# Signs turned by a transposing DMA, a new order of all engines by tile form, and a gate series in halves, in a gated-memory and routed-spline kernel

## The chip, the cores and the metric

One core of a Trainium2 chip. The time is that of one execution on the device in microseconds (us), the median of several runs; a profiled execution gives the trace. The engines are TensorE (PE in the rows; PEld is its weight load), VectorE (DVE), ScalarE (ACT), GpSimd (POOL) and SyncE (SP), which issues most DMAs.

## The reference

For x of 2 x 4096 tokens by 1024, cut to what matters:

```python
shift = silu(causal_conv4(x))                      # per channel
r, k  = split(shift @ in_proj_w.T)                 # 64 each
u     = sigmoid(x @ w0.T @ w1.T + b1) * x
mg    = shift @ mem_gate_w.T + mem_gate_b
sel, tau = softplus(mg[..., :64]), sigmoid(mg[..., 64:])
k     = k / norm(k) * sel ** tau;  g = -sel * tau
S     = exp(g)[:, None] * S + k[:, None] * u[None] # per token, S is 64 x 1024
y     = layernorm(x + SCALE * r @ S + shift * residual_weight)
# second part: every token picks one of 64 tiles and a spline on its 16 columns
xn    = layernorm(y) * gamma + beta
s     = sign(xn)
tile  = argmax over the 8 tiles of the best of 8 clusters of s @ tile_signatures.T
u     = (xn[its 16 columns] - tile_min) / (tile_max - tile_min)   # over all tokens of the tile
out   = layernorm(y + scatter(spline(u, tile)))
```

Only the signs of xn go into the choice of the tile.

## The kernel before

Tokens are worked on in 32 groups of 256, each of two chunks of 128. Phase 1 has one program per engine. A function `step(g, p)` lists what the engine does in one step, on groups in different stages (`of(s)` is the group s steps behind), and the order within a step is written out by hand. `pipeline` runs the first steps one by one, then a loop over pairs of groups; the last groups (the drain) are written out after it. Semaphores tie the engines together: `wait(eng, e, k)` waits until event `e` of group k is set, `after` and `ends` on TensorE do the same for the readers of a PSUM tile.

For one group the work runs as follows. SyncE loads x (`load`, L383). TensorE turns it into channel layout (`fill`, L483) and ScalarE copies that out (L829). The convolution is one tap on ScalarE (`tap0`, L866) and three rounds on VectorE (`conv_round`, L1211, four calls for each half of the channels). ScalarE takes silu (L875). TensorE makes the projections (`projection`, L600, in tiles of 128 rows by 64 columns), the low-rank gate (`t_blocks` L513, `gate_product` L525), and VectorE multiplies the gate on (`gate`, L1225). From the projection come softplus and sigmoid in logarithms: ScalarE's exponentials and logarithms (L902 to L990), VectorE's `gates_ratio` (L1263) and the atanh series `gates_atanh` (L1268 to L1273), and the running sum of g by a scan (`sum_decay`, L1304). GpSimd makes the differences of that sum (L1576 to L1579), ScalarE their exponential (`level_exp`, L990), VectorE the scaled keys and reads (L1364, L1355), TensorE the scores (L545, L548), VectorE masks them (`masked`, L1235), GpSimd assembles them (L368). TensorE sums products, residual and reads of the state into PSUM `OB` (L562, L564, L578) and makes the new states (`states`, L586; `decay` on VectorE, L1249).

Then comes the part of the second layer. ScalarE copies y out (`y_out`, L856), GpSimd makes the mean (L1616), ScalarE the squares (L882), GpSimd the statistics (ten small operations, L1594 to L1603) and four copies for phase 2 (L1609). VectorE writes `yn`, the normalised y (`normed`, L1371). TensorE turns it in 16 transposes (`y_turned`, L493), and ScalarE takes the sign with gamma and beta as scale and bias per channel in eight calls (`signs`, L893). TensorE multiplies the signs with the tiles' signatures (`keys`, L503), VectorE takes the best key (L1378 to L1391), and GpSimd fetches the chosen 16 columns by indirect DMA (`gather`, L1628, L1631). SyncE stores y (L391, L392) and spreads the reads in another layout (`spread`, L399).

ScalarE works with two function tables, one for exponentials and logarithms and one for silu and tanh; each change of table is an instruction of its own (L819). After the loop VectorE takes the extremes of each tile over all tokens in seven batches (`extremes`, ends in `EXT_ENDS`). Phase 2, a block of its own, loads y back, evaluates the splines, normalises and writes out.

## Time and profile before

| | |
|---|---|
| median of 3 runs | 1232.66 us (1232.28 to 1232.77) |
| span of the profiled execution | 1230.0 us |
| TensorE busy | 1084.2 us, 88% |
| VectorE busy | 1091.6 us, 89% |
| ScalarE busy | 936.7 us, 76% |
| GpSimd busy | 840.5 us, 68% |
| granted TensorE clock, mean over the span | 0.928 |

The span runs from the first to the last instruction of the profiled execution; it has no other time of its own, and its span lies 2.7 us under the median of the runs. The shares are averages over phases that differ: the loop over the groups up to about 1000 us, the drain to 1087 us and phase 2 to the end. So the stretches are read apart.

### The profile page before, as it was taken

To read this page: it belongs to the slowest core of one execution; us is meant where nothing else is said; L and a number is where in the kernel's file an instruction comes from. 1 tells how busy PE (TensorE), PEld (TensorE's weight loads), DVE (VectorE), ACT (ScalarE), POOL (GpSimd) and SP (SyncE) were. 2 spreads that over 40 slices of the span, in tenths; PEclk is the share of its full clock that TensorE was granted. 3 is DMA by queue.
4 is the path that set the end of the run, shared out by engine and by line. 5 is a ranking of instruction groups with operands and counts; after the bars stand their busy time and mean duration, and the time that the engine had idled before them with its cause. 6 is when DMAs were issued, how large, how long until landed. Compare 5 with 4: busy or idle time off the path is not lost. (4 is left out here: it accounts for less than half of the span.)

```text
span 1230.0 us, 31439 instructions
## 1 busy us (share of the span) xinstructions
PE 1084.2 (88%) x9273; PEld 721.2 (59%) x9278; DVE 1091.6 (89%) x2549; ACT 936.7 (76%) x1804; POOL 840.5 (68%) x1647
## 2 busy tenths in 40 slices
PE   7789999999999999999999999999999997744410
PEld 5556666666666666666666666766666664421000
DVE  5798999999999999999999999999999998988864
ACT  5668888888888888888888888888888875525863
POOL 3236777777777777777777777777777775635675
PEclk9899999999999999999999999999999997766555
DMA  5112223322322223333332232232323222969999
GB/s 150 40 71 96 99 97 110 109 108 108 108 100 96 98 106 108 108 108 108 108 108 108 108 108 108 108 108 108 108 108 108 108 75 75 388 245 353 415 419 383
DMA packets 63651, 174.89 MB, mean 142 GB/s; under 512 B 11435, under 2 KB 22643, under 8 KB 63606
## 3 DMA queue, kind: packets, MB, share of 16 engines
q1 hardware_dynamic: 52118, 149.33, 32.7%
q10 hardware_dynamic: 5984, 23.07, 4.6%
q0 software_dynamic: 5504, 1.94, 1.0%
q8 instruction: 21, 0.34, 0.1%
q14 instruction: 24, 0.20, 0.0%
HBM read 69.06 MB, written 101.04 MB: 138 GB/s over the span
## 5 line engine op out<-in xcount | busy, mean ns | idle before, releaser
L1211 DVE SCALAR_TENSOR_TENSOR acc<-xT_all,cw_sb,acc 128x256 f32<-128x256 f32 x768 | 325.1, 489 | 0.7 <-ACT acc L866 0.7
L368 POOL TENSOR_TENSOR AT<-AT,Wm 128x128 f32<-128x128 f32 x210 | 126.0, 600 | 81.7 <-DVE AT L1237 67.6
L1576 POOL TENSOR_TENSOR X<-bb 128x64 f32<-128x64 f32 x224 | 117.6, 530 | 56.0 <-DVE bb L1304 48.1
L525 PE MATMUL WKB<-w_sb,tS 128*128 128x512 f32 x256 | 139.6, 627 | 8.7 <-ACT tS L836 4.3
L513 PE MATMUL PR<-xT_all,w_sb 128*128 128x256 f32 x512 | 139.1, 395 | 0.2 <-issue 0.2
L866 ACT ACTIVATE acc<-xT_all,cb_sb,cw_sb 128x256 f32<-128x256 f32 x256 | 132.3, 592 | 0.3 <-DVE xT_all L1197 0.3
L600 PEld LDWEIGHTS PR<-shT,w_mg_sb 128*64 128x64 f32 x2048 | 110.9, 137 | 26.9 <-issue 26.9
L600 PE MATMUL PR<-shT,w_mg_sb 128*64 128x128 f32 x2048 | 126.4, 276 | 0.0
L1628 POOL DMA_INDIRECT gsl<-y_ring,gix x64 | 79.8, 1247 | 65.0 <-DVE gix L1391 54.9
L562 PE MATMUL OB<-th_all,AT 128*128 128x512 f32 x256 | 123.9, 606 | 0.0
L893 ACT ACTIVATE sg<-TS,bet,gam 128x256 f16<-128x256 f32 x244 | 122.9, 557 | 0.7 <-PE TS L493 0.6
L600 PE MATMUL PR<-shT,w_rk_sb 128*64 128x128 f32 x2048 | 122.7, 273 | 0.0
L513 PEld LDWEIGHTS PR<-xT_all,w_sb 128*128 128x128 f32 x512 | 88.3, 192 | 56.7 <-issue 49.1
L829 ACT ACTIVATE xT_all<-TS 128x512 f32<-128x512 f32 x128 | 76.2, 596 | 57.8 <-PE TS L483 49.8
L600 PEld LDWEIGHTS PR<-shT,w_rk_sb 128*64 128x64 f32 x2048 | 114.0, 137 | 0.0
L882 ACT ACTIVATE sq<-y_all,nm 128x1024 bf16<-128x1024 f32 x64 | 73.7, 1151 | 50.3 <-POOL nm L1616 48.0
L1219 DVE SCALAR_TENSOR_TENSOR zT_all<-shT,rw_sb,xT_all 128x256 f32<-128x256 f32 x256 | 106.5, 476 | 0.0
L1631 POOL DMA_INDIRECT gbs<-gb_table,gix x64 | 91.0, 1421 | 21.1 <-issue 21.1
L483 PE MATMUL TS<-ident,xin_all 128*128 128x128 f32 x512 | 81.0, 282 | 13.4 <-POOL prior L1544 6.2
L819 ACT ACT_TABLE_LOAD x66 | 84.7, 1283 | 3.4 <-POOL ident L1522 2.3
L1225 DVE SCALAR_TENSOR_TENSOR th_all<-th_all,xin_all 128x1024 f32<-128x1024 f32 x64 | 80.8, 1262 | 0.0
L483 PEld LDWEIGHTS TS<-ident,xin_all 128*128 128x128 f32 x512 | 61.8, 143 | 32.0 <-issue 17.4
(273 smaller groups left out, 2680.6 us busy)
## 6 DMA issues: line engine op xcount, KB each, us to landing
xin_all<-in_x SPq DMA_DIRECT2D x32, 1024.0 KB, 4.9
y_ring<-y_all SPq DMA_DIRECT2D x32, 1024.0 KB, 4.2
y_scratch<-y_all SPq DMA_DIRECT2D x32, 1024.0 KB, 6.4
own<-y_scratch SPq DMA_DIRECT2D x5, 2048.0 KB, 17.7
rows<-y_scratch SPq DMA_DIRECT2D x4, 2048.0 KB, 13.5
out<-rows ACTq DMA_DIRECT2D x8, 1024.0 KB, 18.0
out<-own ACTq DMA_DIRECT2D x6, 1024.0 KB, 19.2
RX<-RE SPq DMA_DIRECT2D x128, 32.2 KB
```

What stands on the lines that cost most here:

```text
L368: q.tensor_tensor(late, late, Wm[:, :, l, :].rearrange("p c (n h) -> p c n h", h=h), ALU.add)\
L483: i = pe.transpose(TX[:, (blk % 2) * T + c * P:(blk % 2) * T + (c + 1) * P], xin[b][:, c, blk * P:(blk + 1) * P], ident[:])
L513: i = pe.matmul(PR[:, 0:T], w0_sb[:, blk, :], xT[b][:, blk, HIST:HIST + T], start=(blk == 0), stop=(blk == NB - 1))
L525: pe.matmul(WK[h][:], tS[b][:, chunk_cols(c)], w1_sb[:, half_cols(h)], start=True, stop=False)
L562: pe.matmul(OB[:, half_cols(h)], AT[:, c, :], th[b][c][:, half_cols(h)], start=(c == 0), stop=False)
L600: i = pe.matmul(PR[chunk_rows(c), (at + n) * CH:(at + n + 1) * CH], w[:, blk, n * M:(n + 1) * M], shT[:, blk, chunk_cols(c)], start=(opens ...
L866: nc.scalar.activation(acc[:, blk, :], xT[b][:, blk, 0:T], ACT.Identity, scale=cw_sb[:, blk, 0:1], bias=cb_sb[:, blk:blk + 1]).then_inc(e_ ...
L893: nc.scalar.activation(sg[:, blk, :], at[:, (blk % 2) * T:(blk % 2 + 1) * T], ACT.Sign, scale=gam[:, blk:blk + 1], bias=bet[:, blk:blk + 1 ...
L1211: v.scalar_tensor_tensor(acc[:, blk, :], xT[b][:, blk, i:i + T], cw_sb[:, blk, i:i + 1], acc[:, blk, :], ALU.mult, ALU.add).then_inc(e_con ...
L1219: v.scalar_tensor_tensor(zT[b][:, blk, :], shT[:, blk, :], rw_sb[:, blk:blk + 1], xT[b][:, blk, HIST:HIST + T], ALU.mult, ALU.add).then_in ...
L1576: q.tensor_tensor(x_late, b_late, ref, ALU.subtract)
L1631: q.indirect_dma_start(gbs[b][:, c, :], None, gb_table, bass.IndirectOffsetOnAxis(ap=gix[b][:, 0, c:c + 1], axis=0))\
```

## The change

Six things change together.

1. VectorE no longer normalises. `differed` writes threshold times a statistic minus y, where the threshold is -beta/gamma per channel, in token layout; ScalarE takes the sign of mean minus that (two calls of 128x1024 instead of eight of 128x256), also in token layout and in f16. The sign of gamma goes into the signatures `w_key`, now one per block of channels.
2. The turn from token to channel layout is done by two transposing DMAs per group on SyncE's queue (`signs_turned`) instead of 16 transposes of TensorE.
3. The step's order is new on all engines. TensorE's calls are sorted so that those of one tile form stand together. ScalarE loads four tables per step instead of two.
4. The ratio and the atanh series work on halves of 128x128.
5. The statistics have seven operations instead of ten, two copies instead of four; two results are written where phase 2 reads them.
6. Slope signs and spline tables are made on GpSimd at the start instead of on VectorE; the thresholds are made at the start and spread over the partitions by way of DRAM. The drain has a new order, and the batches of the extremes other sizes.

```diff
-    EXT_ENDS = (4, 8, 34, 44, 52, 60, 64)
+    EXT_ENDS = (8, 16, 32, 48, 56, 62, 64)
...
+                def signs_turned(c, k, b):
+                    wait(sp, e_sg[c], k)
+                    earlier(sp, e_key, k, 1)
+                    sp.sem_inc(e_turn.sem, 1)
+                    sp.dma_start_transpose(out=sg[:, :, chunk_cols(c)], in_=sgnT[:, c, :]).then_inc(d_sg[c], 16)
...
+                    if live(g, 5):
+                        store(*of(5))
+                        signs_turned(0, *of(5))
+                        signs_turned(1, *of(5))
+                    if live(g, 3):
+                        spread(*of(3))
                     if live(g, 0) and not (isinstance(g, int) and g - (0) < 2):
                         load(*of(0))
...
                 def keys(k, b):
 
-                    done(pe, e_sg[3], k)
...
+                    for c in range(CPG):
+                        pe.wait_ge(d_sg[c], (k + 1) * 16)
...
-                def signs(f, k, b):
...
-                    wait(act, e_ytr[f], k)
...
-                    at = turned(f, k)
-                    for blk in (2 * f, 2 * f + 1):
-                        nc.scalar.activation(sg[:, blk, :], at[:, (blk % 2) * T:(blk % 2 + 1) * T], ACT.Sign,
-                                             scale=gam[:, blk:blk + 1], bias=bet[:, blk:blk + 1]).then_inc(e_sg[f].sem, 1)
+                def signs(c, k, b):
+
+                    wait(act, e_dif[c], k)
+                    wait(act, e_nm[c], k)
+                    if not first(k):
+                        act.wait_ge(d_sg[c], k * 16)
+                    nc.scalar.activation(sgnT[:, c, :], dif[c][:], ACT.Sign, scale=-1.0, bias=nm[b][:, c:c + 1])\
+                        .then_inc(e_sg[c].sem, 1)
...
                 def gates_atanh(k, b):
 
                     wait(dve, e_gl, k)
-                    v.tensor_scalar(grw[:], gl[:], ATANH[4], None, ALU.mult).then_inc(e_gq.sem, 1)
+                    for n in range(2):
+                        v.tensor_scalar(grw[:, n, :], gl[:, n, :], ATANH[4], None, ALU.mult).then_inc(e_gq.sem, 1)
                     for j in (3, 2, 1):
-                        wait(dve, e_gq, k, 3 - j)
-                        v.scalar_tensor_tensor(grw[:], grw[:], ATANH[j], gl[:], ALU.add, ALU.mult).then_inc(e_gq.sem, 1)
...
+                        for n in range(2):
+                            wait(dve, e_gq, k, 2 * (3 - j) + n)
+                            v.scalar_tensor_tensor(grw[:, n, :], grw[:, n, :], ATANH[j], gl[:, n, :], ALU.add, ALU.mult)\
+                                .then_inc(e_gq.sem, 1)
...
-                def normed(c, k, b):
-
-                    done(dve, e_st, k)
-                    earlier(dve, e_ytr[3], k, 1)
-                    v.tensor_scalar(yn[c][:], y[b][:, c, :], nm[b][:, c:c + 1], st[:, 5, c:c + 1],
-                                    ALU.add, ALU.mult).then_inc(e_yn[c].sem, 1)
+                def differed(c, k, b):
...
+                    wait(dve, e_st, k, 5)
+                    wait(dve, e_sq[c], k)
+                    earlier(dve, e_sg[c], k, 1)
+                    v.scalar_tensor_tensor(dif[c][:], thr[:], st[:, 3, c:c + 1], y[b][:, c, :], ALU.mult, ALU.subtract)\
+                        .then_inc(e_dif[c].sem, 1)
...
+                    r1, r12 = at_group(r1_all, k, CPG), at_group(r12_all, k, CPG)
...
+                    then(q.tensor_tensor(r12, st[:, 2, :], minus_half[:], ALU.pow))
...
+                    then(q.tensor_tensor(st[:, 3, :], st[:, 2, :], r12, ALU.mult))
...
+                    then(q.tensor_tensor(r1, st[:, 1, :], minus_half[:], ALU.pow))
```

TensorE's queue before, inside a step, from the third turn of y (L493) to the keys (L503): L578 are the reads of out, L525 and L526 the low-rank gate's product.

```order
L493 MATMUL TS<-ident,yn 128x128 x4
...
L578 MATMUL OB<-S,RX 128x512 x2
L525 MATMUL WKB<-w_sb,tS 128x512
L526 MATMUL WKB<-b_split,ones_bf 128x512
...
L493 MATMUL TS<-ident,yn 128x128 x4
L525 MATMUL WKB<-w_sb,tS 128x512
L526 MATMUL WKB<-b_split,ones_bf 128x512
L578 MATMUL OB<-S,RX 128x512 x2
...
L500 MATMUL TS<-prior,ones_bf 128x128
L503 MATMUL TS<-w_key,sg 128x8 x16
```

TensorE's queue in the change, from the keys (L537, L540) through the second products of out (L600, L602), a turn of x (L527) and the last gate product (L562, L563) to the reads (L617) and the next group's projections (L642).

```order
L537 MATMUL TS<-prior,ones_bf 128x128
L540 MATMUL TS<-w_key,sg 128x8 x16
L600 MATMUL OB<-th_all,AT 128x512 x2
L602 MATMUL OB<-ident,zT_all 128x128 x8
L527 MATMUL TS<-ident,xin_all 128x128 x4
L562 MATMUL WKB<-w_sb,tS 128x512
L563 MATMUL WKB<-b_split,ones_bf 128x512
L617 MATMUL OB<-S,RX 128x512 x2
...
L642 MATMUL PR<-shT,w_rk_sb 64x128 x16
L642 MATMUL PR<-shT,w_mg_sb 64x128 x16
```

The turns L493 between other forms are gone; the reads (64 rows) and the projections (64 columns) now stand one behind the other.

VectorE's queue before, from the masked products (L1235) through the normalised y (L1371) and the ratio (L1263) to the series (L1268 to L1273) and the decay of the state (L1249).

```order
L1235 TENSOR_TENSOR Wm<-TS,mask 128x448
L1237 TENSOR_SCALAR AT<-ident,TS 128x128
L1371 TENSOR_SCALAR yn<-y_all,nm,st 128x1024
L1263 TENSOR_TENSOR gw<-grw,ge 128x256
L1371 TENSOR_SCALAR yn<-y_all,nm,st 128x1024
L1268 TENSOR_SCALAR grw<-gl 128x256
L1271 SCALAR_TENSOR_TENSOR grw<-grw,gl 128x256 x3
L1273 SCALAR_TENSOR_TENSOR grw<-grw,gw 128x256
L1249 SCALAR_TENSOR_TENSOR S<-S,RX,WKB 128x512
```

VectorE's queue in the change at the same place: L1473 is `differed`, L1357 the ratio, L1304 a conv round of the group behind, L1363 to L1371 the series, L1377 and L1384 what follows it.

```order
L1328 TENSOR_TENSOR Wm<-TS,mask 128x448
L1330 TENSOR_SCALAR AT<-ident,TS 128x128
L1349 TENSOR_SCALAR nl<-WKB 128x128
L1473 SCALAR_TENSOR_TENSOR dif<-thr,st,y_all 128x1024 x2
L1357 TENSOR_TENSOR gw<-grw,ge 128x128 x2
L1304 SCALAR_TENSOR_TENSOR acc<-xT_all,cw_sb,acc 128x256 x4
L1363 TENSOR_SCALAR grw<-gl 128x128 x2
L1367 SCALAR_TENSOR_TENSOR grw<-grw,gl 128x128 x6
L1371 SCALAR_TENSOR_TENSOR grw<-grw,gw 128x128 x2
L1377 SCALAR_TENSOR_TENSOR xs<-xs,grw 128x128
L1384 SCALAR_TENSOR_TENSOR sel<-xs,grw 128x128
```

The two calls on y now stand together ahead of the ratio, a conv round stands between ratio and series, and the series has ten calls.

ScalarE's queue before, round the level exponential (L990): L893 the signs, L856 the copy of y, L844 tanh, L875 silu, L829 a copy of x.

```order
L983 ACTIVATE E<-bb,lkeep 128x128
...
L856 ACTIVATE y_all,ysum<-OB 128x1024
...
L893 ACTIVATE sg<-TS,bet,gam 128x256 x2
L976 ACTIVATE nl<-nl,ln_fix 128x128
L990 ACTIVATE E<-X 128x1024
L819 ACT_TABLE_LOAD
L844 ACTIVATE th_all<-WKB 128x512
...
L875 ACTIVATE shT<-acc 128x1024
...
L829 ACTIVATE xT_all<-TS 128x2x256
```

ScalarE's queue in the change at the same place: L862 the table loads, L1032 the level exponential, L926 the squares, L887 tanh, L918 silu, L872 a copy of x.

```order
L862 ACT_TABLE_LOAD
...
L1025 ACTIVATE E<-bb,lkeep 128x128
L1018 ACTIVATE nl<-nl,ln_fix 128x128
L1032 ACTIVATE E<-X 128x1024
...
L926 ACTIVATE dif,ssm<-y_all,nm 128x1024
L862 ACT_TABLE_LOAD
L887 ACTIVATE th_all<-WKB 128x512
...
L918 ACTIVATE shT<-acc 128x1024
L887 ACTIVATE th_all<-WKB 128x512
...
L872 ACTIVATE xT_all<-TS 128x2x256
```

A table load now stands on either side of the exponentials and the squares; the signs are no longer here but later in the step.

SyncE's queue in the change, one step: L394 and L395 the stores, L401 the transposing DMAs, L408 the spread, ahead of them (L386) the load of the step before.

```order
L386 DMA xin_all<-in_x 128x2x1024
...
L394 DMA y_ring<-y_all 128x2x1024
...
L395 DMA y_scratch<-y_all 128x2x1024
...
L401 DMA_TRANSPOSE sg<-sgnT 128x8x128 x2
...
L408 DMA RX<-RE 64x129 x4
```

The transposing DMAs stand behind the store of their group and ahead of the spread and the next load; before, the spread stood directly behind the stores.

## Rows read from the trace of the kernel before

**Rows 1.** The page's busy time of each engine, share of the span, instructions.

```profile
PE 1084.2 (88%) x9273; PEld 721.2 (59%) x9278; DVE 1091.6 (89%) x2549; ACT 936.7 (76%) x1804; POOL 840.5 (68%) x1647
```

**Rows 2.** Busy time of each engine by stretch (TensorE clock, DMA share, GB/s last).

```profile
500.00:600.00 100.00, 100.00 (x909) 69.30 (x908) 92.97 (x213) 83.42 (x169) 75.81 (x145) 1.00 0.31 112
...
1088.00:1180.00 92.00, 43.40 (x194) 9.45 (x196) 79.48 (x270) 50.84 (x43) 47.41 (x81) 0.56 0.98 382
```

**Rows 3.** The waits inside the loop, 200 to 900 us (total, times, longest).

```profile
DVE Wm L1235 <- PE TS L548: 42.1, 22, 2.0
```

**Rows 4.** Start and duration on VectorE: two scans, the last of the extremes.

```profile
107.51 0.42 DVE L1304 TENSOR_TENSOR_SCAN bb<-ones,gn 128x128 f32<-128x128 f32 x1
...
995.17 0.42 DVE L1304 TENSOR_TENSOR_SCAN bb<-ones,gn 128x128 f32<-128x128 f32 x1
...
1086.37 0.29 DVE L1192 TENSOR_TENSOR ext<-ext,ext_n 128x128 f32<-128x128 f32 x1
```

**Rows 5.** TensorE in order of time in one period of the loop.

```profile
511.93 1.03 PE L513 MATMUL PR<-xT_all,w_sb 128*128 128x256 f32 x4
512.80 0.60 PE L483 MATMUL TS<-ident,xin_all 128*128 128x128 f32 x4
513.23 1.03 PE L513 MATMUL PR<-xT_all,w_sb 128*128 128x256 f32 x4
514.19 1.08 PE L586 MATMUL WKB<-th_all,keT_sb 128*64 128x512 f32 x4
```

**Rows 6.** VectorE in order of time in one period of the loop.

```profile
506.66 1.21 DVE L1225 SCALAR_TENSOR_TENSOR th_all<-th_all,xin_all 128x1024 f32<-128x1024 f32 x1
507.80 1.66 DVE L1219 SCALAR_TENSOR_TENSOR zT_all<-shT,rw_sb,xT_all 128x256 f32<-128x256 f32 x4
...
513.05 0.80 DVE L1371 TENSOR_SCALAR yn<-y_all,nm,st 128x1024 f32<-128x1024 f32 x1
...
515.25 0.54 DVE L1268 TENSOR_SCALAR grw<-gl 128x256 f32<-128x256 f32 x1
...
518.17 0.73 DVE L1249 SCALAR_TENSOR_TENSOR S<-S,RX,WKB 128x512 f32<-128x512 f32 x1
518.83 0.28 DVE L1278 SCALAR_TENSOR_TENSOR xs<-xs,grw 128x128 f32<-128x128 f32 x1
519.03 0.32 DVE L1285 SCALAR_TENSOR_TENSOR sel<-xs,grw 128x128 f32<-128x128 f32 x1
```

**Rows 7.** VectorE in order of time near the start.

```profile
35.61 0.29 DVE L1268 TENSOR_SCALAR grw<-gl 128x256 f32<-128x256 f32 x1 [0.51 <-ACT gl L953]
```

**Rows 8.** Groups of ScalarE's instructions in the loop (busy, mean).

```profile
L893 ACT ACTIVATE sg<-TS,bet,gam 128x256 f16<-128x256 f32 x178 | 89.7, 557 | 0.0
...
L819 ACT ACT_TABLE_LOAD x44 | 56.5, 1283 | 0.8
...
L882 ACT ACTIVATE sq<-y_all,nm 128x1024 bf16<-128x1024 f32 x44 | 50.6, 1151 | 33.5 <-POOL nm L1616 33.5
```

**Rows 9.** GpSimd in order of time: the first and last differences of one group.

```profile
520.38 0.88 POOL L1576 TENSOR_TENSOR X<-bb 128x64 f32<-128x64 f32 x2 [0.43 <-DVE bb L1304]
...
525.97 0.58 POOL L1579 TENSOR_TENSOR X<-bb 128x128 f32<-128x128 f32 x1
```

**Rows 10.** DMA queues and issues (KB each, median us from issue to landing).

```profile
q0 software_dynamic: 5504, 1.94, 1.0%
...
xin_all<-in_x SPq DMA_DIRECT2D x32, 1024.0 KB, 4.9
...
gam<-in_gamma SPq DMA_DIRECT2D x1, 4.0 KB, 2.6
```

**Rows 11.** VectorE in order of time near the start, the setup steps' ends.

```profile
65.59 0.27 DVE L1137 TENSOR_REDUCE sgn<-y_all 128x8 f32<-128x128 f32 x1
...
71.24 0.29 DVE L1268 TENSOR_SCALAR grw<-gl 128x256 f32<-128x256 f32 x1
```

More of the change, by code:

```diff
@@ L355, in pipeline @@
                     step(pair * 2 + 1, 1)
-                for g in range(2 * looped, ends):
-                    step(g, g % 2)
             def assemble(eng, q, k, b):
@@ L1081, in choice_out @@
                     nc.scalar.activation(ohT[:, f * 8:(f + 1) * 8, :], OT[f % 2][:], ACT.Copy).then_inc(s_ohe, 1)
-                pipeline(act, step, NG + 1, 3)
+                tables(SILU_AND_TANH)
+                pipeline(act, step, 3)
+                silu(0, *own(LAST - 1))
+                tap0(0, *own(LAST))
+                tanh(1, *own(LAST - 1))
+                squares(0, *own(LAST - 3))
+                x_out(2, *own(LAST))
+                tables(EXP_AND_LOG)
+                key_scale(*own(LAST - 2))
@@ new lines, in _ @@
+                level_exp(*own(LAST - 2))
+                decay_exp(*own(LAST - 2))
+                y_out(1, *own(LAST - 3))
+                tables(SILU_AND_TANH)
+                silu(1, *own(LAST - 1))
+                tanh(2, *own(LAST - 1))
+                tanh(3, *own(LAST - 1))
+                squares(1, *own(LAST - 3))
+                key_squares(*own(LAST - 1))
+                gates_in(*own(LAST - 1))
+                keys_in(*own(LAST - 1))
+                reads_in(*own(LAST - 1))
@@ new lines, in _ @@
+                t_out(*own(LAST))
+                tau_exp(*own(LAST - 1))
+                sel_log(*own(LAST - 1))
+                y_out(0, *own(LAST - 2))
+                decay_exp(*own(LAST - 1))
+                key_scale(*own(LAST - 1))
+                squares(0, *own(LAST - 2))
+                tables(SILU_AND_TANH)
+                silu(0, *own(LAST))
+                tanh(0, *own(LAST))
+                y_out(1, *own(LAST - 2))
+                silu(1, *own(LAST))
+                squares(1, *own(LAST - 2))
@@ new lines, in _ @@
+                tanh(1, *own(LAST))
+                tables(EXP_AND_LOG)
+                level_exp(*own(LAST - 1))
+                gates_in(*own(LAST))
+                gates_abs(*own(LAST))
+                gates_exp(*own(LAST))
+                gates_log(*own(LAST))
+                gates_inverse(*own(LAST))
+                keys_in(*own(LAST))
+                signs(0, *own(LAST - 2))
+                gates_square(*own(LAST))
+                key_squares(*own(LAST))
+                reads_in(*own(LAST))
@@ L1464, in _ @@
+                gate(0, *own(LAST))
+                keys_scaled(*own(LAST - 1))
+                differed(0, *own(LAST - 2))
+                differed(1, *own(LAST - 2))
                 gates_ratio(*own(LAST))
+                reads_scaled(*own(LAST - 1))
                 gates_atanh(*own(LAST))
@@ L1494, in _ @@
-                extremes(8, 34)
+                extremes(8, 16)
+                differed(0, *own(LAST - 1))
+                differed(1, *own(LAST - 1))
+                extremes(16, 32)
                 best_key(*own(LAST - 1))
-                choice(*own(LAST - 1))
-                for c in range(CPG):
-                    normed(c, *own(LAST))
-                extremes(34, 44)
-                best_key(*own(LAST))
-                choice(*own(LAST))
-                extremes(44, 52)
-                extremes(52, 60)
@@ L1506, in _ @@
+                extremes(62, NC)
             @block.gpsimd
```

829 lines of the change are left out of this document (477 added, 352 removed).

## Prediction

> **What bounds the kernel now.** I read the busy shares first, then the stretches of the span, then the waits inside the loop, and then single instructions in order of time. The shares alone don't decide: TensorE is busy for 88% of the span and VectorE for 89% [rows 1]. The stretches do. In the loop TensorE is busy for all of its 100 us, VectorE for 93, ScalarE for 83 and GpSimd for 76 [rows 2]. From 1088 us on the 16 DMA engines are busy for 98% [rows 2]; that is phase 2, which moves the rows in and out and which this change hardly touches. The wait that ends last in the loop says the same: VectorE has one wait, 42.1 us in 22 groups (1.9 us each), for the last score product of TensorE [rows 3]; TensorE itself waits for nobody. So the loop runs at TensorE's pace. Its period comes from the scan that VectorE runs once per group: from the third, at 107.51 us, to the last but one, at 995.17 us, are 28 periods, 31.70 us each [rows 4]. There are 32 groups; I count 29 periods that the change can shorten.
>
> But the margin is thin. VectorE's own work is 31.70 - 1.91 = 29.8 us per period. A change that takes 2 us from TensorE alone makes VectorE the bound, so the forecast rests on three sums: TensorE's work, VectorE's work, and the chain of dependences that closes on itself once per period.
>
> **TensorE.** The 16 turns of y go away: four calls of four. Four transposes of the same shape, those of x, take 0.43 us from start to start (512.80 to 513.23) [rows 5], so 1.72 us. The second part is the order. A call of the projection of t takes 0.87 us (511.93 to 512.80) where the next call has its tile form, and 0.96 us (513.23 to 514.19) where the next one, the states, has another [rows 5]: about 0.1 us for each change of form. The order of before changes form 13 times per period, that of the change 6 times, so 0.7 us. Sum: 31.70 - 1.72 - 0.70 = 29.3 us.
>
> **VectorE.** Out: the two normed calls and the ratio in one piece between them, 513.05 to 515.25 = 2.20 us; the atanh series in one piece, 515.25 to 518.17 = 2.92 us [rows 6]. Together 5.12 us. In: two differed calls, which read three operands at 128x1024 as the gate does, 1.14 us from start to start (506.66 to 507.80) and 1.21 by itself [rows 6]; I take 1.2 each, 2.4 us. The ratio in two halves of 128x128: operations of that size take 0.20 us from start to start (518.83 to 519.03) [rows 6], so 0.4. The series in ten calls of 128x128 instead of five of 128x256: 2.05 us at a little over 0.2 each. That is a gain although the calls double, because each of the long ones waits for the one ahead; in halves the other half fills that time. The upper bound of the series is what GpSimd beside it costs: the first call takes 0.54 us in the loop and 0.29 us at the start where GpSimd is idle [rows 6, 7]. Stretched so, ten halves would take about 2.7. Sum: 29.8 - 5.1 + 4.9 = 29.5 us, at the upper bound 30.2.
>
> **ScalarE and GpSimd.** Eight signs of 557 ns (4.5 us) become two of 128x1024, at most 1.15 us each, as the squares of that shape take [rows 8]: 2.2 us less. Two more table loads of 1283 ns each [rows 8] give 2.6 back. ScalarE stays near 27 us with about 83 of 100 busy before [rows 2]: not the bound by its sum, but the loads now stand in the chain below. GpSimd loses three of ten statistics and two of four copies, some 1.5 to 2 us of 24; it had room anyway, so this is priced at nothing; the cover is TensorE's and VectorE's work, and without it the 2 us would count.
>
> **The chain.** After the change one loop of dependences goes through all engines once per period: first tap on ScalarE, third conv round of the first half, gate, masked products, differed, ratio, series, scan (15.7 us on VectorE with the values above; a conv round of four calls has the shape of the residual's four, 1.66 us [rows 6]); then GpSimd's differences, 520.38 to 526.55 = 6.2 us [rows 9], or, beside it, VectorE's way to the key scale, 6.7; then ScalarE's level exponential, squares, table load, silu, two tanh, an x and a y copy, 7.0 us by the rows of the same view, back to the first tap. 15.7 + 6.2 (or 6.7) + 7.0 = 28.9 to 29.4 us. All three sums lie within 0.3 us of each other. When three loops of nearly the same length share engines, each adds a little to the others, so I add 0.4 us to the longest and take 30.0 us: 1.7 us per period, 49 us in 29 periods.
>
> **The transposing DMA.** The trace of before has none. Per group two of 128x1024 f16, 256 KB each, leave SyncE's queue behind the store of the same group and ahead of the spread and of the load of x. The second sign ends about 5.3 us after VectorE's step begins (two differed, then ratio and square ahead of the signs, then two signs). TensorE wants the turned signs 12 to 13 us into the step, and VectorE the keys at 13.3. So about 7 us are hidden. Bounds: 4 KB in 1024 pieces land 2.6 us after issue and 1 MB in long rows 4.9 us [rows 10]; by these the pair lands in 3 to 5 us, and costs nothing. The far end is a transfer that moves elements one by one: 131072 pieces per DMA, at the gather queue's 36 ns per packet and engine (1.0% of 16 engines of 1230 us over 5504 packets [rows 10]), 295 us. I take 4 us, by the nearer rows, since 256 KB in runs of 256 B is 1024 pieces, as many as in the small load; the far end goes into the slower rival. Bandwidth is there: DMA is 31% busy in the loop [rows 2].
>
> What SyncE's queue holds behind a late transpose: the spread of RX, on which the reads of out wait, and the load of x two steps ahead. Both have about 3 us of slack by the order, so a pair that lands late by more than that first costs there.
>
> One page speaks against the change. The Trainium skill ("VectorE: DVE Perf Modes", The three transpose paths) gives 1309 ns for a 128x128 bf16 block through the DMA crossbar; eight blocks one after the other would be an estimated 10.5 us per DMA and 20.9 us per group, a period of some 43.6 us, and the time of rival 2 at its far side, near 1575 us. Another page of it ("Advanced Engine Details and Errata", X-Bar Transpose (TRN2)) calls transposing DMAs as fast as ordinary ones, which is the 3 to 5 us above. No row here decides between them.
>
> **Start and end.** The spline tables and slope signs leave VectorE, where they stood in the way from 65.59 to 71.24 us [rows 11]; GpSimd does them while it is idle at the start. That is up to 5.6 us; the steps there are not all bound by VectorE, so I take 3. At the end VectorE is nearly always busy until its extremes finish at 1086.7 us [rows 4]; the sizes of its batches change, their total work doesn't. New is that the last transposes stand behind row loads of phase 2 in SyncE's queue, so that the last keys could come late: 0 to 6 us, I take 3. Phase 2 is as before.
>
> **Sum.** The profiled execution spans 1230.0 us and the median of the runs is 1232.66, 2.7 us above it. 1230.0 - 49 - 3 + 3 + 2.7 = about 1184 us.
>
> **Rivals.**
> 1. The coupled loops bind higher. For: VectorE is at 93% now and its new sum is 29.5 to 30.2; ScalarE's two extra loads lie in the chain; GpSimd's assembly now runs beside differed, ratio and series. If these meet at 30.8 to 31.5 us, the gain is 0.2 to 0.9 us per period: 1207 to 1227 us. Against: TensorE loses 2.4 us, and no single sum reaches 30.8.
> 2. The transposed signs come late (the other side). Beyond about 7 us after the second sign the wait falls on TensorE, whose queue is in order: everything behind the keys, from the second half of out to the next scores, moves with it. With 1.7 us gained, it breaks even at about 9 us. At 10 us the period is 30.0 + 2.7 = 32.7 us and the time about 1260; at 12 us 34.7 and about 1320. For: nothing in the trace shows how long it takes, and the two stand in one queue behind 2 MB of stores that take 4 to 6 us to land. Against: 31% DMA load, and the rows above.
> 3. The change does not do what it says to the period: TensorE's form changes cost less than 0.1 us in the new places and VectorE gives back what the halves save, so that the time stays within 0.2%, which is about what a measurement of this kernel can tell: 1230 to 1235 us.
>
> **How the numbers follow.** The forecast, a period of 29.4 to 30.7 us, 1162 to 1207: 0.67. Rival 1: 0.13. Rival 3: 0.04. Rival 2: 0.16. Faster by over 0.2% are the first two, 0.80. The range leaves out rival 2 and a little at the lower end: 1160 to 1230, which takes in rival 1; the forecast's own range is 1162 to 1207.
>
> **What would show it.** Right: scans about 30.0 us apart; no L493-like turns of y and a stretch of TensorE with some idle time, 97 to 99% busy; VectorE at 97% or more; differed near 1.2 us, halves near 0.2 apart; the sign pair near 1.1 us; transposing DMAs that land within 5 us and no wait of TensorE at the keys. Wrong: a wait of TensorE's keys for the DMA (rival 2); or a period above 30.8 us with VectorE without a gap or the wait at GpSimd's differences and ScalarE's first tap longer than planned (rival 1); or an end more than 10 us longer than before from the last scan to the last store.

## The result and the profile after

The changed kernel takes 1306.54 us (median of 4 runs, 1305.52 to 1310.58) beside 1232.47 us for the one before: ratio 1.0608, 95% interval 1.0592 to 1.0624. The forecast was 1184 us, range 1160 to 1230. It went the other way, by 74 us.

The page of the changed kernel answers to [rows 1]: busy time by engine, and the queue of instruction packets (packets, MB, share of 16 engines).

```profile
PE 1027.9 (79%) x8766; PEld 680.0 (52%) x8766; DVE 1108.0 (85%) x2736; ACT 978.6 (75%) x1682; POOL 767.0 (59%) x1515
...
q14 instruction: 85, 0.70, 0.1%
```

All shares fell, those of TensorE from 88 to 79% and of VectorE from 89 to 85%: nobody is the bound any more, everybody waits. The second line is new to this reading. The page of the kernel before has for the same queue:

```profile
q14 instruction: 24, 0.20, 0.0%
```

24 packets became 85, each of 8 KB. The stretches (columns as in [rows 2]) show that the loop is not slow from its beginning:

```profile
100.00:200.00 100.00, 95.29 (x824) 63.97 (x821) 99.27 (x244) 89.37 (x162) 70.10 (x137) 1.00 0.50 139
500.00:600.00 100.00, 84.55 (x768) 58.63 (x767) 88.68 (x220) 81.90 (x148) 57.66 (x115) 0.93 0.34 96
```

From 100 to 200 us VectorE is busy for 99 of 100 us. From 500 to 600 us it is busy for 89, and every other engine has lost too. The scans (they answer to [rows 4]; the last row is the last of the extremes) say when it changes:

```profile
106.29 0.42 DVE L1403 TENSOR_TENSOR_SCAN bb<-ones,gn 128x128 f32<-128x128 f32 x1
...
198.51 0.42 DVE L1403 TENSOR_TENSOR_SCAN bb<-ones,gn 128x128 f32<-128x128 f32 x1
...
508.84 0.41 DVE L1403 TENSOR_TENSOR_SCAN bb<-ones,gn 128x128 f32<-128x128 f32 x1
...
540.67 0.42 DVE L1403 TENSOR_TENSOR_SCAN bb<-ones,gn 128x128 f32<-128x128 f32 x1
...
1055.03 0.42 DVE L1403 TENSOR_TENSOR_SCAN bb<-ones,gn 128x128 f32<-128x128 f32 x1
...
1075.50 0.42 DVE L1403 TENSOR_TENSOR_SCAN bb<-ones,gn 128x128 f32<-128x128 f32 x1
...
1159.91 0.29 DVE L1285 TENSOR_TENSOR ext<-ext,ext_n 128x128 f32<-128x128 f32 x1
```

The first periods after the third scan are 30.7 to 30.8 us, close to the forecast. From 198.51 us on they are 36.5 and 31.8 by turns (472.50, 508.84, 540.67, ...). The first six groups are written out one by one; then begins the loop over pairs of groups. So something costs once per pass of the loop. From the third scan to the last but one are 948.7 us, 61.1 more than before; the end, from the last scan to the last of the extremes, takes 84.7 us in place of 61.1. With 1.2 us gained at the start, 9.9 at the last scan and 0.3 lost in phase 2 this is the whole difference of the spans (73.8 us).

The waits (200 to 900 us; total, times, longest) answer to [rows 3]:

```profile
POOL X L1766 <- DVE bb L1403: 104.5, 20, 9.7
ACT gl L995 <- DVE gw L1357: 93.2, 20, 8.1
PE WKB L562 <- DVE S L1342: 77.3, 20, 7.4
...
DVE dif L1473 <- issue: 60.7, 10, 6.5
```

GpSimd, ScalarE and TensorE wait for VectorE, and VectorE waits ten times, once per pass, ahead of `differed`, for 6 us, and for no engine or landing that the profile shows ("issue"). In order of time, the first step of one pass and the second one of the same pass:

```profile
499.27 2.48 DVE L1473 SCALAR_TENSOR_TENSOR dif<-thr,st,y_all 128x1024 f32<-128x1024 f32 x2 [5.63 <-issue]
501.68 0.48 DVE L1357 TENSOR_TENSOR gw<-grw,ge 128x128 f32<-128x128 f32 x2
503.62 1.67 DVE L1304 SCALAR_TENSOR_TENSOR acc<-xT_all,cw_sb,acc 128x256 f32<-128x256 f32 x4 [1.46 <-issue]
505.21 0.35 DVE L1363 TENSOR_SCALAR grw<-gl 128x128 f32<-128x128 f32 x2
...
530.95 2.67 DVE L1473 SCALAR_TENSOR_TENSOR dif<-thr,st,y_all 128x1024 f32<-128x1024 f32 x2
533.55 0.75 DVE L1357 TENSOR_TENSOR gw<-grw,ge 128x128 f32<-128x128 f32 x2
534.22 2.47 DVE L1304 SCALAR_TENSOR_TENSOR acc<-xT_all,cw_sb,acc 128x256 f32<-128x256 f32 x4
536.61 0.61 DVE L1363 TENSOR_SCALAR grw<-gl 128x128 f32<-128x128 f32 x2
```

In the first step the two calls of `differed`, the first work of the loop's code, come after 5.63 us of waiting, and the conv round behind the ratio after another 1.46 us. In the second step the same instructions follow each other without a gap.

### The profile page after: what moved, and what is told of

Same layout as the page of the kernel before. It is cut to its first block and busy times, and to the rows that moved or that the text cites. A ratio compares the mean times of both kernels' runs of the same rounds, so it can differ in the third digit from the quotient of the medians.

```text
span 1303.8 us, 30190 instructions
## 1 busy us (share of the span) xinstructions
PE 1027.9 (79%) x8766; PEld 680.0 (52%) x8766; DVE 1108.0 (85%) x2736; ACT 978.6 (75%) x1682; POOL 767.0 (59%) x1515
## 5 line engine op out<-in xcount | busy, mean ns | idle before, releaser
L1304 DVE SCALAR_TENSOR_TENSOR acc<-xT_all,cw_sb,acc 128x256 f32<-128x256 f32 x768 | 347.9, 512 | 14.7 <-issue 13.6
L562 PE MATMUL WKB<-w_sb,tS 128*128 128x512 f32 x256 | 148.4, 663 | 95.2 <-DVE S L1342 94.3
L1766 POOL TENSOR_TENSOR X<-bb 128x64 f32<-128x64 f32 x224 | 88.9, 403 | 146.1 <-DVE bb L1403 146.1
L1473 DVE SCALAR_TENSOR_TENSOR dif<-thr,st,y_all 128x1024 f32<-128x1024 f32 x64 | 82.7, 1331 | 73.7 <-issue 73.6
L600 PE MATMUL OB<-th_all,AT 128*128 128x512 f32 x256 | 125.7, 614 | 9.8 <-POOL AT L371 6.8
L642 PE MATMUL PR<-shT,w_rk_sb 128*64 128x128 f32 x2048 | 124.4, 274 | 3.1 <-ACT shT L918 3.1
L642 PEld LDWEIGHTS PR<-shT,w_rk_sb 128*64 128x64 f32 x2048 | 112.1, 137 | 27.6 <-issue 24.0
L550 PE MATMUL PR<-xT_all,w_sb 128*128 128x256 f32 x512 | 122.3, 385 | 0.7 <-ACT xT_all L872 0.7
L642 PE MATMUL PR<-shT,w_mg_sb 128*64 128x128 f32 x2048 | 122.7, 273 | 0.0
L642 PEld LDWEIGHTS PR<-shT,w_mg_sb 128*64 128x64 f32 x2048 | 114.0, 137 | 0.0
L995 ACT ACTIVATE gl<-gw 128x256 f32<-128x256 f32 x32 | 13.3, 417 | 122.1 <-DVE gw L1357 122.1
L562 PEld LDWEIGHTS WKB<-w_sb,tS 128*128 128x128 f32 x256 | 43.9, 209 | 116.9 <-DVE S L1342 91.6
L550 PEld LDWEIGHTS PR<-xT_all,w_sb 128*128 128x128 f32 x512 | 94.1, 194 | 15.3 <-ACT xT_all L872 1.1
L527 PE MATMUL TS<-ident,xin_all 128*128 128x128 f32 x512 | 86.6, 296 | 17.1 <-DMA xin_all<-in_x 7.3
L527 PEld LDWEIGHTS TS<-ident,xin_all 128*128 128x128 f32 x512 | 66.3, 153 | 62.2 <-issue 49.5
L1768 POOL TENSOR_TENSOR X<-bb 128x64 f32<-128x64 f32 x192 | 98.3, 512 | 0.0
L1822 POOL DMA_INDIRECT gbs<-gb_table,gix x64 | 76.3, 1193 | 20.3 <-issue 17.0
## 6 DMA issues: line engine op xcount, KB each, us to landing
y_scratch<-y_all SPq DMA_DIRECT2D x32, 1024.0 KB, 10.5
own<-y_scratch SPq DMA_DIRECT2D x5, 2048.0 KB, 17.7
```

Of the source, the lines that this page charges most:

```text
L527: i = pe.transpose(TX[:, (blk % 2) * T + c * P:(blk % 2) * T + (c + 1) * P], xin[b][:, c, blk * P:(blk + 1) * P], ident[:])
L550: i = pe.matmul(PR[:, 0:T], w0_sb[:, blk, :], xT[b][:, blk, HIST:HIST + T], start=(blk == 0), stop=(blk == NB - 1))
L562: pe.matmul(WK[h][:], tS[b][:, chunk_cols(c)], w1_sb[:, half_cols(h)], start=True, stop=False)
L600: pe.matmul(OB[:, half_cols(h)], AT[:, c, :], th[b][c][:, half_cols(h)], start=opens, stop=False)
L642: i = pe.matmul(PR[chunk_rows(c), (at + n) * CH:(at + n + 1) * CH], w[:, blk, n * M:(n + 1) * M], shT[:, blk, chunk_cols(c)], start=(opens ...
L1304: v.scalar_tensor_tensor(acc[:, blk, :], xT[b][:, blk, i:i + T], cw_sb[:, blk, i:i + 1], acc[:, blk, :], ALU.mult, ALU.add).then_inc(e_con ...
```

## The experiments

**Is it the code?** Theory A: VectorE's instructions for the loop are fetched anew in each pass, because of where the loop lies in its program. Theory B: `differed` waits for a landing, the transposing DMA of the group before above all. A few memsets at the head of VectorE's program shift the loop and change nothing else. For 14 of them (`pad14`):

```diff
+                for n in range(14):
+                    v.memset(pad_t[0:1, n:n + 1], 0.0)
                 v.memset(S[0][:], 0.0).then_inc(s_cv, 1)
                 bias_parts()
```

> The changed kernel with 14 one-element memsets put at the head of VectorE's program, so that its loop lies 14 instructions further on; no work, wait or order is changed. Theory A (VectorE's loop code is refetched once per pass of two groups, because of where the loop lies): the 5.6 us wait ahead of differed and the 1.5 us wait behind the ratio vanish, instruction packets in the loop fall from five per pass to none, scans stand about 30.8 us apart, and the time is about 1306 - 13 x 6.8 = 1218 us. Theory B (the wait ahead of differed is one for the transposing DMA of the group before, or for another landing): nothing changes, 1306 us.

> The changed kernel with 128 such memsets instead of 14: as many as one 8 KB instruction packet holds at 64 bytes an instruction. Theory A: the loop lies against the packets' bounds as it did without memsets, so both waits are back: 36.5 and 31.8 us by turns, about 1306 us, and up to 8 us more for the memsets themselves. If it were the memsets as such that help (a shift of the start), this would be as fast as with 14. Theory B: 1306 us.

> The kernel before with 35 memsets at the head of VectorE's program, so that its loop begins ahead of a packet bound and ends as far behind the third one as the changed kernel's does. Theory A: it gets the same two waits per pass, VectorE has 1.9 us to spare per group, so 13 passes x 3 to 7 us: 1270 to 1325 us. Theory B: nothing, 1232 us.

Measured: with 14 memsets 1224.79 us, ratio 0.9917 (0.9900 to 0.9933); with 128 memsets 1308.10 us, 1.0587 (1.0568 to 1.0605); the kernel before with 35 memsets 1298.55 us, 1.0508 (1.0491 to 1.0526). The instruction packets of `pad14`, and its VectorE for one period:

```profile
q14 instruction: 25, 0.20, 0.1%
```

```profile
506.81 0.42 DVE L1406 TENSOR_TENSOR_SCAN bb<-ones,gn 128x128 f32<-128x128 f32 x1
...
527.87 2.68 DVE L1476 SCALAR_TENSOR_TENSOR dif<-thr,st,y_all 128x1024 f32<-128x1024 f32 x2
530.48 0.74 DVE L1360 TENSOR_TENSOR gw<-grw,ge 128x128 f32<-128x128 f32 x2
531.15 2.47 DVE L1307 SCALAR_TENSOR_TENSOR acc<-xT_all,cw_sb,acc 128x256 f32<-128x256 f32 x4
533.54 0.61 DVE L1366 TENSOR_SCALAR grw<-gl 128x128 f32<-128x128 f32 x2
...
537.68 0.42 DVE L1406 TENSOR_TENSOR_SCAN bb<-ones,gn 128x128 f32<-128x128 f32 x1
```

25 packets, no waits, scans 30.87 us apart, VectorE busy for 99.07 of 100 us (500 to 600 us). 14 memsets are worth 82 us, and 35 of them cost the kernel before 62 us; that one then waits ahead of its normed call, the first work of its loop, 4.0 us a pass (35.7 us in 9 passes).

Theory B falls, since the memsets touch no landing. The trace of the changed kernel says the same: behind the branch that closes the loop even the first register instruction, which has no wait in its record, begins 6.5 to 7.3 us later; with 14 memsets it begins 0.3 us later. Next, how the loop must lie:

> The changed kernel with 80 memsets at the head of VectorE's program: the loop begins 4 instructions ahead of ... what is taken from the runs with 14, 128 and none as a packet bound 353 instructions in, that is at 421 of 353 to 480, crosses two bounds (481, 609) and ends at 657, 48 behind the second. The kernel before, which has no such waits, also crosses two bounds and ends 55 behind the second; the changed kernel and the one before with 35 memsets end 96 and 90 behind theirs. Theory A1 (what counts is how far behind its last bound the loop ends): no waits, scans 30.8 us apart, about 1225 us. Theory A2 (what counts is that the loop lies in two packets and not in three, and the kernel before is spared for another reason): the waits are there, about 1306 us.

> With 110 memsets: the loop runs from 451 to 687 and ends 78 behind the second bound. Theory A1, with a limit somewhere between 55 and 90: either way; with the limit at half a packet (64): the waits are there, about 1306 us. Theory A2: the waits are there, about 1306 us.

> The kernel before with 12 memsets: VectorE's loop runs from 328 to 548 and ends 67 behind its last packet bound; 55 is spared and 78 is not. With the limit at half a packet (64 instructions) the waits come, one per pass, about 1290 to 1300 us; with a limit above 67, 1232 us.

Measured: 1225.72, 1304.57 and 1236.45 us, one run each; the page counts 26 and 86 instruction packets for the first two.

Put together. The expectations count VectorE's instructions from the head of its program and leave out the waits that stand there as instructions of their own. They take the packet bounds at 353, 481 and 609: the place of the second wait, and 128 instructions on. In the trace 50 (before) or 51 (changed) records of each pass are such waits; with them a pass has 272 instructions before and 288 after the change. The second wait of a pass shows where the first bound lies in it (in the first three rows good to an instruction or two), the memsets shift it, and the next bounds follow 128 apart:

| kernel | loop from, to (without waits) | end behind the second bound | a pass, with waits | instructions of the pass ahead of each bound in it | waits for code |
|---|---|---|---|---|---|
| before | 315, 536 | 55 | 272 | 38, 166 | no |
| before, 12 memsets | 327, 548 | 67 | 272 | 26, 154 | no |
| before, 35 memsets | 350, 571 | 90 | 272 | 3, 131, 259 | yes |
| changed | 341, 577 | 96 | 288 | 12, 140, 268 | yes |
| changed, 14 memsets | 355, 591 | one bound, 110 | 288 | 126, 254 | no |
| changed, 80 memsets | 421, 657 | 48 | 288 | 60, 188 | no |
| changed, 110 memsets | 451, 687 | 78 | 288 | 30, 158, 286 | yes |
| changed, 128 memsets | 469, 705 | 96 | 288 | 12, 140, 268 | yes |

By the count without waits a loop over two bounds fetches when it ends 78 or more behind the second and not when it ends 67 or less; half a packet (64), which two of the expectations tried, is refuted by 67, and no reason for such a limit is in sight. With the waits counted the limit is a third bound. Every loop with three bounds inside waits for code, and none with two. The packets bear this out. In the pass of the changed kernel whose branch is at 492.5 us, the instructions behind the three bounds begin at 503.6, 529.2 and 557.0 us, and a packet is recorded 0.7, 4.6 and 0.8 us after them; the other two of the five (497.1 and 501.8 us) come in the first wait and at the edge of the second. So Theory A2 had the right kind of rule with one packet too few: loops that lie in three packets are spared. Why three packets stay and a fourth makes the loop fetch anew, the runs don't say.

**The drain.** SyncE's queue at the end of the changed kernel, and TensorE there:

```profile
1071.65 7.49 SPq L401 DMA_TRANSPOSE sg<-sgnT  x1
1079.24 2.45 SPq L408 DMA_DIRECT2D RX<-RE  x4
...
1119.01 9.64 SPq L401 DMA_TRANSPOSE sg<-sgnT  x1
```

```profile
1085.42 2.08 PE L617 MATMUL OB<-S,RX 64*128 64x512 f32 x4 [11.05 <-issue]
...
1133.43 0.27 PE L537 MATMUL TS<-prior,ones_bf 96*128 96x128 bf16 x1 [15.73 <-DMA sg<-sgnT]
```

The first transposing DMA at 1071.65 us stands behind 4 MB of row loads and takes 7.49 us to be issued; the spread behind it comes at 1079.24, the last of its four parts lands at 1085.33, and TensorE's reads, which need it, begin at 1085.42 after 11.05 us of waiting. The next one (1119.01) again has 4 MB ahead of it, takes 9.64 us, and the keys wait 15.73. The edit of `pad14_drain` puts the small transfers first:

```diff
                 store(*own(LAST - 2))
-                first_rows()
-                signs_turned(0, *own(LAST - 2))
                 spread(*own(LAST - 1))
+                signs_turned(0, *own(LAST - 2))
                 signs_turned(1, *own(LAST - 2))
+                first_rows()
                 spread(*own(LAST))
                 store(*own(LAST - 1))
-                third_rows()
                 signs_turned(0, *own(LAST - 1))
-                later_rows()
                 signs_turned(1, *own(LAST - 1))
+                third_rows()
                 store(*own(LAST))
                 signs_turned(0, *own(LAST))
                 signs_turned(1, *own(LAST))
+                later_rows()
```

> As with 14 memsets, and in the drain SyncE issues the spreads and the transposing DMAs of the last three groups ahead of the row loads of phase 2, which come later. Theory (the 11 us wait of the reads and the 15.7 and 6.2 us waits of the keys in the drain come from 2 to 4 MB of row loads ahead in the queue): 15 to 20 us less than with 14 memsets alone, about 1200 us. Rival (phase 2 needs those loads early and pays for them): 0 to 5 us less.

Measured: 1209.49 us, ratio 0.9790 (0.9773 to 0.9806), so 15 us less than `pad14`. The last two pairs of transposing DMAs are issued in 2.6 and 5.0 us:

```profile
1026.43 2.63 SPq L402 DMA_TRANSPOSE sg<-sgnT  x2
1029.18 0.52 SPq L464 DMA_DIRECT2D rows<-y_scratch  x1
...
1038.32 5.00 SPq L402 DMA_TRANSPOSE sg<-sgnT  x2
1043.50 0.45 SPq L471 DMA_DIRECT2D th_all<-y_scratch  x1
```

Phase 2 hardly pays for the later loads: from the last of the extremes to the end are 143.9 us, in `pad14` 143.1.

**The transposing DMAs in the loop.** `noturn` takes the DMA out of `signs_turned` and lets the keys wait for the signs alone; the turned signs are set to zero once.

```diff
                     sp.sem_inc(e_turn.sem, 1)
-                    sp.dma_start_transpose(out=sg[:, :, chunk_cols(c)], in_=sgnT[:, c, :]).then_inc(d_sg[c], 16)
...
-                    for c in range(CPG):
-                        pe.wait_ge(d_sg[c], (k + 1) * 16)
+                    done(pe, e_sg[1], k)
```

> pad14_drain without the transposing DMAs: the turned signs stay zero, so every token chooses by the prior alone; the signs themselves are still made. Theory (in the loop the turned signs land in time and cost nothing; in the drain the keys wait 15 us for them): the period stays at 30.8 us, and the time falls by 3 to 12 us, ratio 0.970 to 0.977. Rival (the 131072 small pieces of each pair load SyncE's queue and delay the stores, the spread and the load of x, and with them the loop): the period falls below 30.5 us, the time by over 12 us.

Measured: 1213.66 us, 0.9856 (0.9835 to 0.9878). The scans stand 30.80 and 30.86 us apart, as with the DMAs: in the loop they cost nothing. The time did not fall: the span is 4.2 us longer than with them (1210.2 beside 1206.0), the ratio by 0.7%. Of this 2.9 us are there at the third scan (109.05 beside 106.14 us; the zeroing takes 1.8 us on GpSimd at the start), 2 us lie between last scan and last extremes. What the DMAs still cost in the drain is left open, since with one tile chosen by all tokens the work behind the choice is not the same.

**The halves.** `whole` is `pad14_drain` with the ratio and the series in one piece, and 38 memsets so that the loop begins at the same instruction; `no_halves` is the changed kernel with that one part undone and no memsets; `no_halves_drain` has the new drain too.

```diff
-                    for n in range(2):
-                        v.tensor_scalar(grw[:, n, :], gl[:, n, :], ATANH[4], None, ALU.mult).then_inc(e_gq.sem, 1)
+                    v.tensor_scalar(grw[:], gl[:], ATANH[4], None, ALU.mult).then_inc(e_gq.sem, 1)
...
-                        for n in range(2):
-                            wait(dve, e_gq, k, 2 * (3 - j) + n)
-                            v.scalar_tensor_tensor(grw[:, n, :], grw[:, n, :], ATANH[j], gl[:, n, :], ALU.add, ALU.mult)\
-                                .then_inc(e_gq.sem, 1)
+                        wait(dve, e_gq, k, 3 - j)
+                        v.scalar_tensor_tensor(grw[:], grw[:], ATANH[j], gl[:], ALU.add, ALU.mult).then_inc(e_gq.sem, 1)
```

> The kernel with memsets and the new drain (pad14_drain, ratio 0.979), with the ratio and the series in one piece again, and the memsets set to 38 so that the loop begins at the same instruction, 355. Theory (VectorE is the bound, and halves take less of it): the series takes 2.9 us in place of 2.0 to 2.4 and the ratio 0.6 in place of 0.5, so the period is 31.4 to 31.8 us in place of 30.8, and the time 16 to 28 us longer, ratio 0.992 to 1.002. Rival (the chain through GpSimd and ScalarE is the bound, and the shorter series only moves a wait): within 5 us of pad14_drain.

> The changed kernel with one part undone: the ratio and the series in one piece again, no memsets, the drain as changed. VectorE's loop gets 16 instructions shorter and begins and ends where that of the kernel before does (317 to 536, 55 behind its last packet bound). Theory (the halves bring nothing to the period, and their instructions alone push the loop over the limit): no waits of VectorE for code, scans 30.7 us apart, about 1222 us, ratio 0.990. Rival (the position matters in another way than by the end of the loop): 34 us per group, about 1305 us.

> The same with the new drain of SyncE's queue: the fastest version that these runs point to, without any memsets. Expected as no_halves less 15 us: about 1205 us, ratio 0.977.

Measured: `whole` 1205.49 us, 0.9778 (0.9759 to 0.9797); `no_halves` 1223.80 us, 0.9927 (0.9910 to 0.9943); `no_halves_drain` 1208.65 us, 0.9795 (0.9779 to 0.9811). VectorE of `whole`:

```profile
530.09 0.68 DVE L1359 TENSOR_TENSOR gw<-grw,ge 128x256 f32<-128x256 f32 x1
530.69 2.46 DVE L1307 SCALAR_TENSOR_TENSOR acc<-xT_all,cw_sb,acc 128x256 f32<-128x256 f32 x4
533.08 0.54 DVE L1364 TENSOR_SCALAR grw<-gl 128x256 f32<-128x256 f32 x1
533.65 1.41 DVE L1367 SCALAR_TENSOR_TENSOR grw<-grw,gl 128x256 f32<-128x256 f32 x3
535.10 0.42 DVE L1369 SCALAR_TENSOR_TENSOR grw<-grw,gw 128x256 f32<-128x256 f32 x1
```

The series takes 2.4 us (533.08 to about 535.5), as much as in halves (`pad14`, 533.54 to about 536.0), not the 2.9 of before: its middle calls take 447 ns where they took 585. Before, GpSimd's assembly ran beside the series (from 513.28 us for 4.68 us); in the new order it is nearly over by then (in the changed kernel from 531.21 us for 5.79 us, and the series begins at 536.61). Its period is 30.69 us, 0.14 less than with halves. So the halves bring nothing, and the 16 to 28 us that `whole` was expected to lose were not lost. It was the halves' instructions, 17 in the loop and 24 ahead of it, that put a third bound into the loop: without them a pass has 271 instructions with bounds behind 36 and 164, almost as in the kernel before, and does not wait. `whole`, `no_halves_drain` and `pad14_drain`, whose intervals overlap, are the fastest full versions here, 2% under the kernel before.

**What holds the period at 30.8 us.** `short_conv` is `pad14_drain` with the third conv round of the second half adding only 32 of 256 tokens; `short_sq` has the squares of the first chunk over 128 of 1024 channels; `short_both` has both.

```diff
-                        v.scalar_tensor_tensor(acc[:, blk, :], xT[b][:, blk, i:i + T], cw_sb[:, blk, i:i + 1],
+                        n = 32 if h == 1 and i == HIST else T
+                        v.scalar_tensor_tensor(acc[:, blk, 0:n], xT[b][:, blk, i:i + n], cw_sb[:, blk, i:i + 1],
...
-                    nc.scalar.activation(dif[c][:].bitcast(BF16)[:, 0:D], y[b][:, c, :], ACT.Square, bias=nm[b][:, c:c + 1],
+                    n = P if c == 0 else D
+                    nc.scalar.activation(dif[c][:].bitcast(BF16)[:, 0:n], y[b][:, c, 0:n], ACT.Square, bias=nm[b][:, c:c + 1],
```

> pad14_drain with work left out: the last conv round of the second half of the channels adds only 32 of 256 tokens, in four calls as before, which takes about 1.2 to 1.3 us per period from VectorE at a place that is on none of the dependences that close the period. Theory (VectorE, 99% busy, is the bound by its sum): the period falls from 30.8 by what is left out until the next bound, 29.4 to 29.6 us, and the time by 35 to 40 us. Rival (the chain through GpSimd, ScalarE and back is the bound and VectorE's share only shows that it is filled): the period stays within 0.3 us of 30.8.

> pad14_drain with work left out of ScalarE alone: the squares of the first chunk cover 128 of 1024 channels, about 0.9 us less per period, in the stretch from the logarithm of sel to the first tap in which ScalarE never idles (505.6 to 521.6 us in the run with the short conv round). Theory (the period closes over VectorE from first tap to scan, 16.1 us, and over ScalarE's queue from that logarithm to the first tap, 14.6 us with three table loads, and VectorE's sum stands 0.2 to 0.3 us under that): 30.5 to 30.6 us, 6 to 9 us less in all, as VectorE's sum is next. Rival (VectorE's sum alone is the bound): 30.8, within 3 us of pad14_drain.

> Both pieces of work left out, the short conv round and the short squares. Theory: the chain is 0.9 us shorter and VectorE's sum 1.3 us, so the period falls from 30.7 to 29.8 us, and the time by about 26 us against the short conv round alone, ratio 0.957. Rival (the chain closes over GpSimd's differences, or TensorE's 95 to 96% is the bound): 30.4 us or more, under 10 us less.

Measured: 1206.04 us, 0.9779 (0.9763 to 0.9796); 1208.67 us, 0.9802 (0.9785 to 0.9818); 1191.66 us, 0.9662 (0.9646 to 0.9678). The periods are 30.70, 30.82 and 30.24 us, beside 30.83. Each alone brings next to nothing, 0.1 us at most, against both theories; both together bring 0.6 us. So two limits stand 0.1 us apart. One is VectorE's sum: taking work from ScalarE does not move it. The other shows in `short_conv`, VectorE and ScalarE of one period:

```profile
505.35 0.22 DVE L1394 TENSOR_SCALAR gl<-sel 128x128 f32<-128x128 f32 x1
...
520.18 1.95 DVE L1308 SCALAR_TENSOR_TENSOR acc<-xT_all,cw_sb,acc 128x256 f32<-128x256 f32 x4 [0.40 <-ACT acc L910]
...
536.09 0.22 DVE L1394 TENSOR_SCALAR gl<-sel 128x128 f32<-128x128 f32 x1
```

```profile
505.60 0.31 ACT L1014 ACTIVATE lsel<-gl 128x128 f32<-128x128 f32 x1 [0.27 <-DVE gl L1394]
505.93 1.28 ACT L863 ACT_TABLE_LOAD   x1
...
510.76 1.28 ACT L863 ACT_TABLE_LOAD   x1
...
514.84 1.28 ACT L863 ACT_TABLE_LOAD   x1
...
519.53 2.08 ACT L910 ACTIVATE acc<-xT_all,cb_sb,cw_sb 128x256 f32<-128x256 f32 x4
```

VectorE (L1394, 505.35 us) releases ScalarE's last logarithm, ScalarE works without a gap from 505.60 us, three table loads among it, until its first tap (519.53), for which VectorE's conv round waits 0.40 us; that round leads, 15.9 us later, to the next L1394 at 536.09. 14.8 + 15.9 = 30.7 us. With both cut, TensorE too is nearly full, 97.56 of 100 us.

The expectation of 29.8 us for `short_both` was too low, and that of the rival too high; which of the three limits holds the last 0.4 us was not separated.

## Why the prediction was wrong

Of the 122 us between forecast and result, 82 go with the 14 memsets, that is with code fetched in every pass. About 24 are the period, 30.85 us in place of 30.0 in 28 periods, and the remaining 16 or so lie at the start and, most of them, at the end.

- **TensorE, 29.3 us: not tested to the end, but not the bound.** In `pad14` it is busy for 94.5 of 100 us, which is 29.1 us of 30.8.
- **VectorE, 29.5 us (30.2 at the upper bound): mis-sized by 1.1 us.** Busy for 99.07 of 100 us, it has 30.6 us of work per period in `pad14`. The two `differed` take 2.61 us from start to start (`pad14`, 527.87 to 530.48), not 2.4; the ratio 0.67, not 0.4; the series 2.4, not 2.05; and the conv round between ratio and series 2.39 us (531.15 to 533.54), not 1.66: GpSimd's assembly runs there now. Together these are 1.6 us; what took 0.5 us less than assumed was not followed up. The prediction put that slowing on the series alone, as an upper bound; by these rows it falls on what stands beside the assembly. The changed kernel has the counterpart in each pass: in the first step, where the wait lets the assembly end first (at 497.99 us), the conv round takes 1.67 us and the series in halves 2.0, as forecast; in the second, with the assembly beside it, the conv round takes 2.47. No run moved the assembly by itself. And the gain of the halves was measured against a series that stood in the contended place.
- **The chain, 28.9 to 29.4 us: the wrong link.** The prediction led it through GpSimd's differences or VectorE's key scale (6.2 or 6.7 us) and then 7.0 us of ScalarE. It closes over ScalarE's own queue, 14.8 us from the last logarithm to the first tap, with three table loads of 1.28 us in it: about 1 us longer. That loads in the chain matter was seen, but ScalarE's sum was read as "not the bound".
- **The period of 30.0 us:** without the fetching it is 30.8, the lower edge of rival 1; its mechanism holds, two loops of nearly the same length, neither of which pays when shortened alone.
- **The transposing DMA: right, in the loop.** It lands 3.9 us after issue in the median:

```profile
L401 SPq DMA_TRANSPOSE sg<-sgnT x64: 1232/1258/9636, 101.8 to 1139.0; - x64
...
DMA to landing us min/median/max: 3.1/3.9/14.3
```

  The forecast took 4 us, and `noturn` shows no price in the loop. The prediction's estimate of 10.5 us for one such DMA, worked out from 1309 ns per block in the Trainium skill ("VectorE: DVE Perf Modes", The three transpose paths), is not borne out. That transposing DMAs are as fast as ordinary ones, as the Trainium skill says ("Advanced Engine Details and Errata", X-Bar Transpose (TRN2)), fits the 3.9 us, though no run moves the same bytes both ways. Rival 2, the one on the other side, had the sign right and the mechanism wrong.
- **The failing step: that a loop's code is free.** The change was priced by the duration of its instructions; their number and place were not priced, and the sum that gave 1184 us has no term for them. The halves lengthened a pass of VectorE's loop to 288 instructions (271 without them, 272 before) and put a third packet bound into it, which no sum of busy times shows, and the loop's 13 passes take 68.3 us each where `pad14` takes 61.7: 86 us, about the 82 us that the 14 memsets give back. The Trainium skill ("Runtime: NRT & Kernel Launch", Instruction fetch mechanics) says that a taken branch whose target is out of the two blocks held has it fetched before work goes on. The wait at the head of the loop and the 61 more packets agree in kind; the sizes differ: packets here hold 128 instructions, not 256, and a loop that lies in three of them runs without a fetch (before, 272 instructions, 24 packets in all), one that lies in four does not.
- **Start: 3 us forecast, 1.2 measured** at the third scan (106.29 beside 107.51 us).
- **End: 3 us forecast, 0 to 6 as the range, 23.6 measured** from the last scan to the last of the extremes. That scan came 9.9 us earlier against the one ahead of it, so the net loss from the last scan but one on is 13.7 us; with the new drain (`pad14_drain`) that stretch is about 3 us shorter than before. The mechanism was named (the last transposes behind row loads), but not that SyncE itself stands at the issue (7.5 and 9.6 us) and so holds back the spread as well. That the row loads land after 13.5 and 17.7 us in the median stood in the profile of before.

## What to carry to other kernels

Count the instructions of each engine's loop, waits included, before and after a change, and look at the instruction packets of the page: packets that come back in every pass, with a wait of "issue" at the loop's first instruction, are code, and moving or shortening the loop removes them. Price an operation by the rows of the place where it will stand, not of the place where it stood, since contention belongs to the place. Where two limits are within a per cent of each other, shortening one alone shows nothing; cut both before calling either harmless.

## What the runs showed of the hardware that was not expected

VectorE's loop of 271 to 288 instructions runs without any fetch or with about five 8 KB packets per pass (61 more in 13 passes), depending on where it lies: with two packet bounds inside it ran freely in every version tried, with three it fetched in every pass. For the changed kernel that is 5.6 and 1.5 us of waiting per pass, 82 us in the whole, for a shift of 14 instructions. A conv round of four calls takes 1.6 us from start to start alone and 2.4 us beside GpSimd's assembly. A transposing DMA of 256 KB costs SyncE 1.26 us at the issue in the median, and up to 9.64 us behind 4 MB of loads.
